# Moving the twelfth addition of each batch's probabilities from GpSimd to VectorE, in the next batch ahead of its first maximum

**Profile.** One profiled execution on the slowest core, in us unless ns is written; L12 is line 12 of the kernel. 1 busy time (PEld: TensorE's weight loads), 2 busy tenths in 40 slices (PEclk: granted clock), 3 DMA queues, 4 the chain that ended last, 5 costly groups with the idle time before them and its releaser, 6 DMA issues. The chain is left out here.

```text
span 1748.0 us, 25773 instructions
## 1 busy us (share of the span) xinstructions
PE 1663.2 (95%) x8354; PEld 732.1 (42%) x8354; DVE 1094.9 (63%) x1759; ACT 739.1 (42%) x1369; POOL 1087.7 (62%) x480
## 2 busy tenths in 40 slices
PE   7789999999999999999999999989999999999998
PEld 7422332333323323233233232322655554656554
DVE  5447665666566756666567657667555567655676
ACT  2335545445455455454545455543323420323420
POOL 1179999999999999999999999990101200001200
PEclk9789999999999999999999999999999999999999
DMA  8322111111121111111211111100612100021000
GB/s 272 100 48 67 40 36 48 55 37 39 36 69 39 36 39 52 49 39 36 59 48 36 36 39 57 30 24 14 259 30 44 25 1 13 13 46 29 13 1 25
DMA packets 61563, 86.47 MB, mean 49 GB/s; under 512 B 20186, under 2 KB 48290, under 8 KB 60260
## 3 DMA queue, kind: packets, MB, share of 16 engines
q1 hardware_dynamic: 61508, 85.75, 16.8%
HBM read 44.43 MB, written 2.16 MB: 27 GB/s over the span
## 5 line engine op out<-in xcount | busy, mean ns | idle before, releaser
L403 POOL TENSOR_TENSOR shared<-shared 128x1024 f32<-128x1024 f32 x372 | 921.3, 2478 | 85.1 <-ACT shared L471 59.9
L543 DVE TENSOR_REDUCE maxes<-m_bank 128x1 f32<-128x801 f32 (+1 forms) x512 | 482.4, 984 | 388.5 <-PE m_bank L687 387.6
L471 ACT ACTIVATE shared<-s_bank 128x512 f32<-128x512 f32 (+1 forms) x832 | 474.7, 599 | 455.9 <-PE s_bank L708 442.4
L719 PE MATMUL v_bank<-shared,kv_both 128*64 128x512 f32 (+1 forms) x1664 | 409.3, 610 | 0.0
L705 PE MATMUL s_bank<-q_both,k_both 128*128 128x512 f16 (+1 forms) x832 | 325.7, 391 | 17.0 <-ACT shared L471 12.8
L708 PE MATMUL s_bank<-q_shift,k_one 65*128 65x512 f16 (+1 forms) x832 | 319.8, 384 | 1.7 <-DMA q_shift<-shift_row 1.7
L705 PEld LDWEIGHTS s_bank<-q_both,k_both 128*128 128x128 f16 (+1 forms) x832 | 81.2, 98 | 352.1 <-ACT shared L471 209.3
L1172 POOL TENSOR_TENSOR xs<-xs,xmax 128x512 f32<-128x512 f32 x32 | 33.4, 1043 | 259.2 <-DVE xmax L1391 259.2
L719 PEld LDWEIGHTS v_bank<-shared,kv_both 128*64 128x64 f32 (+1 forms) x1664 | 100.3, 137 | 205.8 <-issue 155.1
L687 PE MATMUL m_bank<-k_one,q_max 64*128 64x512 f16 (+2 forms) x512 | 132.4, 339 | 21.0 <-DVE maxes L543 14.0
L687 PE MATMUL m_bank<-k_both,q_max 64*128 64x512 f16 (+2 forms) x512 | 132.5, 339 | 0.0
(11 more groups left out here) (176 smaller groups left out, 1759.0 us busy)
## 6 DMA issues: line engine op xcount, KB each, us to landing
kv_both<-kv_next SPq DMA_DIRECT2D x32, 416.0 KB, 2.9
raw<-in_ctx SPq DMA_DIRECT2D x32, 384.0 KB
q_both<-q_hi SPq DMA_DIRECT2D x128, 64.0 KB, 2.1
wo<-in_wo SPq DMA_DIRECT2D x2, 2048.0 KB, 11.2
k_one<-k_both SPq DMA_DIRECT2D x32, 128.0 KB, 2.2
q_shift<-q_lo SPq DMA_DIRECT2D x64, 64.0 KB, 2.0
wide_k<-in_zeros SPq DMA_DIRECT2D x2, 2048.0 KB, 17.8
q_max<-q_hi SPq DMA_DIRECT2D x31, 128.0 KB, 2.1
```

Of the source, the lines that this page charges most:

```text
L403: pool.tensor_tensor(sums[j][0:rows(k), :, :], before[0:rows(k), :, :], probs[k % RING][0:rows(k), :, :], ALU.add).then_inc(sum_added, 1)
L471: act.activation(probs[k % RING][0:n_rows, half, :], s_bank[u % 2][0:n_rows, :], ACT.Exp).then_inc(exp_done, 1)
L543: dve.tensor_reduce(maxes[:, g, part:part + 1], m_bank[r][:, 0:end - first], AX.X, ALU.max).then_inc(max_taken, 1)
L719: last = pe.matmul(v_bank[DC * half:DC * half + DC, :], kv[j][0:rows(t), t, :], probs[t % RING][0:rows(t), half, :], start=(t == 0), stop= ...
```

**Starting point.**

| | before |
| --- | --- |
| median of three runs | 1748.6 us |
| profiled execution | 1749.77 us, its span 1748.0 us |
| TensorE busy | 1663.2 us (95%) |
| VectorE busy | 1094.9 us (63%) |
| ScalarE busy | 739.1 us (42%) |
| GpSimd busy | 1087.7 us (62%) |
| GpSimd busy from 600 to 900 us | 283.54 of 300 us |
| TensorE busy from 600 to 900 us | 295.48 of 300 us |
| line 403, GpSimd's additions | 372, 921.3 us, 2478 ns each |

**Computes.**

```python
q_big = jnp.einsum('bshk,hkq->bshq', (hidden_q @ Wq.T).reshape(b, s, H, K), w_kc_q)
kv_rope = kv_c * cos[None] + _rotate_half(kv_c) * sin[None]
q_r = jnp.einsum('bshq,hqr->bhsr', q_big, W_qr)
k_r = jnp.einsum('bld,hdr->bhlr', kv_rope, W_kr)
scores = jnp.einsum('bhsr,bhlr->bhsl', q_r, k_r)
attn = jax.nn.softmax(scores, axis=-1)
ctx_c = jnp.einsum('bhsl,bld->bhsd', attn, kv_rope)
ctx_lat = jnp.einsum('bhsd,hkd->bshk', ctx_c, w_kc_kv)
out = ctx_lat.reshape(b, s, H * K) @ Wo.T
```

**Patch.** GpSimd's loop leaves out its last pass (k = 12), after the parts of the loop that are made ahead of the addition. VectorE makes that addition at the start of its program for the next batch, when the last exponential and the eleventh addition are there. GpSimd's first addition of the next batch now waits for it, since the counter of additions must go up in order. The last batch is as it was, but VectorE makes batch 30's twelfth addition ahead of it.

```diff
@@ GpSimd
                         if exists(b + 2) and k == KEY_LOW_K[j]:
                             key_lows(b + 2, j)
-                        if not exists(b + 1):
+                        if not exists(b + 1) or k == ADDS:
                             continue
 
                         pool.wait_ge(exp_done, UNITS * b + 2 * k + 2)
                         if k == 1:
+                            if not (isinstance(b, int) and b < 1):
+                                pool.wait_ge(sum_added, ADDS * b)
                             if not (isinstance(b, int) and b < 2):
                                 pool.wait_ge(sum_ready, b - 1)
                             before = probs[0]
@@ VectorE
+            def add_last(b, j):
+                dve.wait_ge(exp_done, UNITS * (b + 1))
+                dve.wait_ge(sum_added, ADDS * (b + 1) - 1)
+                n_rows = rows(ADDS)
+                dve.tensor_tensor(sums[j][0:n_rows, :, :], sums[j][0:n_rows, :, :], probs[ADDS % RING][0:n_rows, :, :], ALU.add).then_inc(sum_added, 1)
+
             def step(i):
                 for j in range(2):
                     b = 2 * i + j
                     behind = not (isinstance(b, int) and b == 0)
+                    if behind:
+                        add_last(b - 1, 1 - j)
                     if not exists(b + 1):
                         last_batch(b, j)
                         continue
```

**Effect.** About level: a run takes 0.48% more time than it did.

The kernel with the change takes 1754.99 us, the median of nine runs (1752.81 to 1757.54), beside 1748.45 us for the kernel before in nine runs. The ratio is 1.0048 with a 95% interval of 1.0035 to 1.0060: 0.48% slower, about 8 us; the two medians alone differ by 6.5 us. The forecast was no change, 1748.5 us, with a range up to 1752.0.

What follows compares the result with a forecast made beforehand. TensorE was taken to bound the first attention's stage. With 0 us in the steady batches, +0.2 us at the end and up to 1 us less if column sums were held up, it predicted 1748.5 us, 1745.2 to 1752.0.

Steps and rivals of the forecast that it cites:

- GpSimd's additions don't bound the steady batches: First attention's stage: TensorE sets the time, two batches about 70.5 us; GpSimd is nearly as full but not in its way.
- ScalarE's waits of up to 1.1 us for GpSimd: Twelve waits of ScalarE for GpSimd's additions, 13.2 us in 1040 us, read as coincidences because scores arrive at the same moment.
- The VectorE addition: Even batch's start: VectorE makes the twelfth addition in about 1.23 us, from 655.4 to about 656.6, ahead of its maximum at 657.76.
- GpSimd would go on 1.1 us earlier in even batches: Even batch's start: GpSimd waits for VectorE's twelfth addition and then goes on about 1.1 us earlier than before.
- nothing leaves TensorE: Steady batches: the change takes no work from TensorE, which sets the time, so it brings 0 us there.
- The forecast of slower: Twelfth addition disturbed to over 2.4 us, first maximum 0.5 us late in sixteen even batches: 1757 us; slower's chance 0.13.
- The last batch was put at +0.2 us: Last batch: layer norm waits for batch 30's last exponential, some 5 us late; all but about 0.2 us is caught up.

**Why the prediction was wrong.**

The main cause: with one addition less, GpSimd runs 0.84 us earlier through every even batch. VectorE's rotary products there used to start 1.65 us into one of GpSimd's additions, and now start when the next one is 0.08 us old. They are held until that addition is over, take 4.02 us instead of 2.45, and the score maximum behind them comes so late that TensorE idles 0.65 us. Two batches take 71.29 us instead of 70.57. Twelve such pairs make 8.6 us by this; the measured ratio is 1.0048 (1.0035 to 1.0060), about 8 us. With GpSimd held up again by 1.04 us of useless work, everything else of the change in place, the kernel took 1748.25 us and 70.57 us for two batches: the loss is gone. With nothing on VectorE, and one GpSimd addition of odd batches shortened by 0.88 us, it took 1754.9 us and 71.25 us: the loss is there.

Six kernels give the same sum in their even batches. "Into" is the time from the start of GpSimd's addition to the start of the products:

| kernel | into, us | products, us | sum | two batches, us |
| --- | --- | --- | --- | --- |
| before | 1.65 | 2.45 | 4.10 | 70.57 |
| only even batches' additions moved | 1.53 | 2.57 | 4.10 | 70.57 |
| change, GpSimd held up 1.04 us | 1.58 | 2.52 | 4.10 | 70.57 |
| addition of odd batches cut to 16 columns | 0.95 | 3.15 | 4.10 | 70.57 |
| addition of odd batches cut to 608 columns | 0.11 | 3.99 | 4.10 | 71.25 |
| the change | 0.08 | 4.02 | 4.10 | 71.29 |

The products end 4.10 us after the addition began: its 2.35 us and 1.75 us of their own. In the odd batches the sum is 4.10 us too, with products of 2.98 us before and 3.12 us after, which cost nothing. The runs also show the margin: after products of 3.40 us the profile shows no wait of TensorE, after 3.60 us 0.23 us, 3.69 us 0.33, 3.99 us 0.62 and 4.02 us 0.65, so everything beyond about 3.4 us was TensorE's loss.

The Trainium skill bears on this, in "SBUF — State Buffer", section "Who interferes with whom" and the summary of rules behind it: a VectorE instruction with two inputs in SBUF, the on-chip memory, and a GpSimd instruction that reads SBUF exclude each other, and the one that comes second is blocked until the first is over. The traces agree, with 4.02 us at 0.08 us into the addition and 2.45 us at 1.65. The page also says that a `tensor_reduce` never contends, and VectorE's maxima took 0.98 us each before and after.

Step by step:

- That GpSimd's additions don't bound the steady batches was right. Cut to 16 columns in every odd batch, the twelfth addition brought nothing (1747.09 us, 0.9978 to 1.0003).
- That ScalarE's waits of up to 1.1 us for GpSimd were coincidences was right. With only the even batches' additions moved, the wait of 1.10 us is still there, but the profile puts it down to TensorE's scores, and two batches still took 70.57 us. The kernel before, then that one:

```profile
660.00 1.08 ACT L471 ACTIVATE shared<-s_bank 128x512 f32<-128x512 f32 x2 [1.10 <-POOL shared L403]
...
657.65 1.08 ACT L473 ACTIVATE shared<-s_bank 128x512 f32<-128x512 f32 x2 [1.10 <-PE s_bank L718]
```

- The VectorE addition was put at 1.23 us, in an idle stretch ahead of the maximum. It measured 1.22 us at the start of even batches and ended 1.11 us ahead of the maximum. At the start of odd batches it took 1.22 us as well with the change, and 2.59 us when only the even batches' additions were moved, where it met GpSimd's operation on the keys, without harm.
- That GpSimd would go on 1.1 us earlier in even batches was right in kind; it was 0.84 us. The step that failed is the next one: "nothing leaves TensorE", and so 0 us in the steady batches. The GpSimd stream was taken to be off the path and its shift free. It isn't free, because how long VectorE's products take depends on where they fall among GpSimd's additions, and the maximum behind them feeds TensorE: 4.02 us instead of 2.45, and 0.65 us of waiting in each of twelve pairs. The trace before had the sign: the products' mean was 2673 ns, against 1884 ns for the first two, which run while GpSimd does nothing.
- The forecast of slower named the right thing, VectorE and GpSimd disturbing each other and TensorE waiting 0.5 us in sixteen even batches (1757 us), but put it at the moved addition and the first maximum. There they didn't meet: at the start of even batches GpSimd waits for the addition, and it took 1.22 us. They meet 20 us later, at an operation that wasn't changed. That its 8 us and the measured 8 us agree is luck: it is another operation, and 0.72 us in twelve pairs instead of 0.5 us in sixteen batches.
- The last batch was put at +0.2 us, with VectorE's layer norm some 5 us late. The layer norm started 5.3 us late, measured from ScalarE's copy of the last maxima, but VectorE's first addition there only 1.0 us late, and the reciprocal came 17.42 us behind that copy in both. One reason wasn't foreseen: the layer norm's last four operations (line 102) took 3.35 us beside GpSimd's twelfth addition before, and 1.39 us now that GpSimd is silent there.

**What to carry to other kernels.**

An engine off the critical path is not free to move when its operations and those of an engine close to the path hold each other up: taking work from GpSimd shifts its later operations up to its next wait, and a VectorE operation such as the products here is long or short by where it falls among them. Before such a change, list the VectorE operations whose durations vary from case to case, find how far into a GpSimd operation they start, and add the shift; if one lands just behind a start, expect nearly the whole GpSimd operation as a wait. The margin to check is that of the next result another engine needs, here the maximum behind the products.

**What the runs showed of the hardware.**

- The wait between the two engines is inside the durations on both sides and in no wait of the profile: VectorE's products read 1.88 us with GpSimd silent and 2.45, 3.12 or 4.02 us with it, and GpSimd's addition 2.35 or 3.89 us. Only the times of their starts tell.
- Doing less made the kernel slower, and doing still less made it as fast as before: 1024, 608 and 16 columns in one GpSimd addition gave 1748.29, 1754.9 and 1747.09 us. What counted was not how much earlier GpSimd was (some 0.9 and 1.73 us), but where the products then started within its additions, which follow each other at 2.43 us from start to start.
